# Nodes in runs of 32 on the partitions, maxima spread by one product, and the first split of x before the second cast

## The diff under test

Node 32p + n now lies on partition p as tile n, where it was node 128n + p; the adjacency is laid out on the host to match. The load of wn0 moves from the queue of SP to that of ScalarE. The maxima are spread in one product: VectorE multiplies the identity by the column of maxima (`set_apart`), a product of ones with this diagonal puts all 128 maxima on every partition, and each partition takes its own maximum. ScalarE splits x for block 0 before it casts block 1; VectorE casts block 0 before the scales are made and splits its half of block 0 right after them.

```diff
-        by_node = lambda t: t.rearrange("(n p) d -> p n d", p=P)
+        by_node = lambda t: t.rearrange("(p n) d -> p n d", p=P)
...
-            sp.dma_start(turned[:, 0:D], wn0).then_inc(wn0_in, 16)
...
+            act.dma_start(turned[:, 0:D], wn0).then_inc(wn0_in, 16)
...
-            for n in range(EARLY):
+            cast(0)
+            act.wait_ge(scale_ready, 1)
+            split_x(0)
+            for n in range(1, EARLY):
                 cast(n)
-            act.wait_ge(scale_ready, 1)
             for s in range(GROUPS):
                 for c in range(CHUNKS):
-                    if s == 0:
+                    if s == 0 and c:
                         split_x(c)
...
-            def turn_peaks(cols, n):
-
-                pe.wait_ge(peaks_ready, n)
-                for k, col in enumerate(cols):
-                    mm = pe.matmul(ps[0:1, MA, k * P:(k + 1) * P], bound[:, col:col + 1], ident[:], start=True, stop=True)
-                mm.then_inc(peaks_turned, 1)
-
             def spread_peaks(count, n):
 
-                pe.wait_ge(row_ready, n)
-                pe.matmul(ps[:, MB, 0:count], ones[0:1, :], brow[0:1, 0:count], start=True, stop=True).then_inc(spread, 1)
+                pe.wait_ge(apart_ready, n)
+                pe.matmul(ps[:, MB, 0:count * P], ones[:], apart(n)[:, 0:count, :].rearrange("p k i -> p (k i)"),
+                          start=True, stop=True).then_inc(spread, 1)
...
                     if g == LAST and jg == 3:
-                        pe.wait_ge(g1_copied, LAST)
-                        turn_peaks((2,), 2)
-                    if g == LAST and jg == 4:
                         pe.wait_ge(u_copied, LAST)
                         spread_peaks(1, 2)
...
             pass3_part(1, most, 0)
-            pe.wait_ge(g1_copied, GROUPS)
-            turn_peaks((3,), 3)
-            pass3_part(2, most, 0)
             pe.wait_ge(u_copied, GROUPS)
             spread_peaks(1, 3)
+            pass3_part(2, most, 0)
             pass3_part(3, most, 0)
...
+            def set_apart(cols, n):
+
+                if n == 1:
+                    dve.wait_ge(consts_ready, 4)
+                else:
+                    dve.wait_ge(spread, n - 1)
+                for k, col in enumerate(cols):
+                    ins = nc.vector.tensor_scalar(apart(n)[:, k, :], ident[:], bound[:, col:col + 1], None, ALU.mult)
+                ins.then_inc(apart_ready, 1)
+
             def make_scales(first, count, n):
 
-                dve.wait_ge(peaks_turned, n)
-                nc.vector.tensor_reduce(brow[0:1, 0:count], ps[0:1, MA, 0:count * P].rearrange("p (k i) -> p k i", k=count),
-                                        AX.X, ALU.max).then_inc(row_ready, 1)
                 dve.wait_ge(spread, n)
+                link(nc.vector.tensor_reduce(widened[:, 0:count], ps[:, MB, 0:count * P].rearrange("p (k i) -> p k i", k=count),
+                                             AX.X, ALU.max))
...
-            nc.vector.tensor_reduce(bound[:, 0:1], peaks[:, 0:4], AX.X, ALU.max).then_inc(peaks_ready, 1)
-            link(make_scales(0, 2, 1))
+            link(nc.vector.tensor_reduce(bound[:, 0:1], peaks[:, 0:4], AX.X, ALU.max))
+            dve.wait_ge(bound_ready, 1)
+            set_apart((0, 1), 1)
+            cast(0)
+            make_scales(0, 2, 1)
+            split_x_lo(0)
...
-        np.asarray(adj).reshape(GROUPS, GW, CHUNKS, GT, P).transpose(0, 2, 4, 3, 1)).reshape(NCHUNK, P, CW)
+        np.asarray(adj).reshape(P, GROUPS, GT, P, CHUNKS, GT).transpose(1, 4, 3, 5, 2, 0)).reshape(NCHUNK, P, CW)
```

More of the change, by code:

```diff
@@ L110, in graph_layers @@
         bound = sb("bound", [P, 5], F32)
-        brow = sb("brow", [P, 4], F32)
+        widened = sb("widened", [P, 2], F32)
         clamped = sb("clamped", [P, 4], F32)
@@ L126, in graph_layers @@
         rstd = sb("rstd", [P, GT], F32)
-        odd = sb("odd", [P, 1], F32)
         general = sb("general", [1, 1], I32)
@@ L146, in graph_layers, with apart @@
         words = a8[:].rearrange("p g t i -> p (g t i)").bitcast(U32)
+        def apart(n):
+            space = turned[:, 2 * D:4 * D] if n == 1 else hidden[:, 0:2 * D] if n == 2 else turned[:, 0:2 * D]
+            return space.rearrange("p (k i) -> p k i", k=2)
         x_in = [sem(f"x_in{q}") for q in range(4)]
@@ L155, in graph_layers @@
         dve_chain = sem("dve_chain")
-        peaks_ready = sem("peaks_ready")
-        peaks_turned = sem("peaks_turned")
-        row_ready = sem("row_ready")
+        apart_ready = sem("apart_ready")
         spread = sem("spread")
         scale_ready = sem("scale_ready")
+        eps_ready = sem("eps_ready")
         x_hi = sem("x_hi")
@@ L165, in graph_layers @@
         looked = sem("looked")
-        odd_ready = sem("odd_ready")
-        odd_turned = sem("odd_turned")
         pass1_done = sem("pass1_done")
@@ L319, in group_std @@
                 act.wait_ge(var_ready, s + 1)
+                act.wait_ge(eps_ready, 1)
                 nc.scalar.activation(std2[:], mv[:, :, 1], ACT.Sqrt, bias=eps4_sx, scale=4.0).then_inc(std_ready, 1)
@@ L509, in _ @@
             pe.wait_ge(consts_ready, 4)
-            pe.wait_ge(bound_ready, 1)
-            turn_peaks((0, 1), 1)
             spread_peaks(2, 1)
@@ L583, in _ @@
                 if t == FLAG_TURN_AT:
-                    pe.wait_ge(odd_ready, 1)
-                    pe.matmul(ps[0:1, MA, 0:P], odd[:], ident[:], start=True, stop=True).then_inc(odd_turned, 1)
+                    spread_peaks(1, 4)
                 pass3_part(t, most, 0)
@@ L621, in link @@
                 dve.wait_ge(dve_chain, steps[0])
+            def set_apart(cols, n):
[6 more added lines that the diff above has]
+                ins.then_inc(apart_ready, 1)
             def make_scales(first, count, n):
-                dve.wait_ge(peaks_turned, n)
-                nc.vector.tensor_reduce(brow[0:1, 0:count], ps[0:1, MA, 0:count * P].rearrange("p (k i) -> p k i", k=count),
-                                        AX.X, ALU.max).then_inc(row_ready, 1)
                 dve.wait_ge(spread, n)
+                link(nc.vector.tensor_reduce(widened[:, 0:count], ps[:, MB, 0:count * P].rearrange("p (k i) -> p k i", k=count),
+                                             AX.X, ALU.max))
                 cols = slice(first, first + count)
-                link(nc.vector.tensor_scalar(clamped[:, cols], ps[:, MB, 0:count], 2.0 ** -36, 2.0 ** 100, ALU.max, ALU.min))
+                link(nc.vector.tensor_scalar(clamped[:, cols], widened[:, 0:count], 2.0 ** -36, 2.0 ** 100, ALU.max, ALU.min))
                 link(nc.vector.tensor_scalar(expo[:, cols], clamped[:, cols].bitcast(I32), EXP_MASK, None, ALU.bitwise_and))
+                nc.vector.tensor_scalar(scale[:, cols].bitcast(I32), expo[:, cols], -1.0,
+                                        float((2 * 127 + SPLIT_EXP) * EXP_ONE), ALU.mult, ALU.add).then_inc(scale_ready, 1)
                 link(nc.vector.tensor_scalar(inv[:, cols].bitcast(I32), expo[:, cols], float(SPLIT_EXP * EXP_ONE), None,
                                              ALU.subtract))
-                return nc.vector.tensor_scalar(scale[:, cols].bitcast(I32), expo[:, cols], -1.0,
-                                               float((2 * 127 + SPLIT_EXP) * EXP_ONE), ALU.mult, ALU.add)
             looks = [0]
@@ L657, in cast, with split_x_lo @@
                                       saturate=False).then_inc(cast_dve, 1)
+            def split_x_lo(c):
+                dve.wait_ge(x_hi, c + 1)
+                tiles = slice(c * GT, (c + 1) * GT)
+                nc.vector.scalar_tensor_tensor(xparts[:, tiles, D:2 * D], rows[:, tiles, :], scale[:, 0:1],
+                                               xparts[:, tiles, 0:D], ALU.mult, ALU.subtract).then_inc(x_lo, 1)
             def norm_stats(s):
@@ L711, in _ @@
             nc.vector.tensor_scalar(eps4_sx, scale[:, 0:1], scale[:, 0:1], 4 * EPS, ALU.mult, ALU.mult
-                                    ).then_inc(scale_ready, 1)
-            for n in range(EARLY):
+                                    ).then_inc(eps_ready, 1)
+            for n in range(1, EARLY):
                 cast(n)
@@ L716, in _ @@
                 for c in range(CHUNKS):
[L717 to L721, removed]
+                    if s == 0 and c:
+                        split_x_lo(c)
                     n = s * CHUNKS + c
@@ L768, in _ @@
             link(ins)
-            nc.vector.tensor_reduce(bound[:, 2:3], peaks[:, 0:LAST], AX.X, ALU.max).then_inc(peaks_ready, 1)
-            make_scales(2, 1, 2).then_inc(scale_ready, 1)
+            link(nc.vector.tensor_reduce(bound[:, 2:3], peaks[:, 0:LAST], AX.X, ALU.max))
+            set_apart((2,), 2)
+            make_scales(2, 1, 2)
             dve.wait_ge(cast_act, NCHUNK)
@@ L776, in _ @@
             copy_u(LAST)
-            peak_g1(LAST, bound[:, 3:4]).then_inc(peaks_ready, 1)
-            make_scales(3, 1, 3).then_inc(scale_ready, 1)
```

(9 more changed lines are left out.)

## The program it belongs to

```python
x1 = layernorm(x + (x + adj @ x))

def layer(h, w_self, w_neigh):
    return relu(h @ w_self.T + (adj @ h) @ w_neigh.T)

h = layer(x1, w_self_0, w_neigh_0)
out = layernorm(x1 + layer(h, w_self_1, w_neigh_1))
```

## Where the time went without the edit

| | before |
|---|---|
| profiled execution | 409.87 us |
| its span | 408.1 us |
| mean granted TensorE clock | 0.993 |
| TensorE busy | 375.8 us (92%) |
| VectorE busy | 237.3 us (58%) |
| ScalarE busy | 114.6 us (28%) |
| chain that ended last: PE, DMA, DVE, ACT | 79%, 9%, 7%, 2% |
| loads of the adjacency | 64 of 1024 KB |
| loads of x | 4 of 512 KB |

### Its profile

One profiled execution on the slowest core, in us unless ns is written; L12 is line 12 of the kernel. 1 busy time (PEld: TensorE's weight loads), 2 busy tenths in 40 slices (PEclk: granted clock), 3 DMA queues, 4 the chain that ended last, 5 costly groups with the idle time before them and its releaser, 6 DMA issues.

```text
span 408.1 us, 7144 instructions
## 1 busy us (share of the span) xinstructions
PE 375.8 (92%) x2816; PEld 279.6 (69%) x2816; DVE 237.3 (58%) x683; ACT 114.6 (28%) x165; POOL 0.9 (0%) x8
## 2 busy tenths in 40 slices
PE   0496899999999999999999999999999999999992
PEld 0284667667587776867854764554888888888882
DVE  3755445262442625336242588834369999999985
ACT  1763345344344354253311311014110000001000
POOL 0000000000000000000000000000000000000000
PEclk9998999999999999999999999999999999999998
DMA  9999998999899897997500000000330000100010
GB/s 252 399 413 360 349 389 343 413 328 373 317 364 414 328 391 302 373 382 307 221 26 0 2 2 0 0 2 0 104 104 27 2 28 26 29 2 27 27 34 22
DMA packets 23536, 76.28 MB, mean 187 GB/s; under 512 B 1488, under 2 KB 14288, under 8 KB 15312
## 3 DMA queue, kind: packets, MB, share of 16 engines
q1 hardware_dynamic: 19280, 73.73, 47.7%
q10 hardware_dynamic: 4224, 2.10, 1.7%
HBM read 71.63 MB, written 4.19 MB: 186 GB/s over the span
## 4 chain that ended last, share of the span: by engine, by line
PE 79%; DMA 9%; DVE 7%; ACT 2%; SPq 2%; issue 1%; DVEq 0%
PE ps L562 27%; PE ps L488 24%; PE ps L452 20%; DMA stage<-in_adj_t 9%; PE ps L505 4%; PE ps L479 2%; PE ps L472 1%; ACT a L313 1%; DVE rows L691 1%; DVE a L655 1%; DVE stats L667 1%; SPq L237 1%; DVE rows L663 1%; PE ps L463 1%; DVE rows L664 1%
## 5 line engine op out<-in xcount | busy, mean ns | idle before, releaser
L452 PE MATMUL ps<-xparts,a 128*128 128x256 f16 x1024 | 122.1, 277 | 11.4 <-ACT a L313 4.5
L452 PEld LDWEIGHTS ps<-xparts,a 128*128 128x128 fp8e4 x1024 | 100.4, 99 | 34.2 <-ACT a L313 9.6
L488 PE MATMUL ps<-a,gparts 128*128 128x512 fp8e4 x512 | 116.4, 379 | 0.0
L562 PE MATMUL ps<-stage,a 128*128 128x256 f16 x1024 | 112.8, 273 | 0.3 <-DVE rows L815 0.3
L562 PEld LDWEIGHTS ps<-stage,a 128*128 128x128 fp8e4 x1024 | 99.8, 98 | 12.8 <-DVE rows L815 0.6
L488 PEld LDWEIGHTS ps<-a,gparts 128*128 128x128 f16 x512 | 49.8, 98 | 55.7 <-issue 3.1
L313 ACT ACTIVATE a<-stage 128x1024 fp8e4<-128x1024 int32 x64 | 67.0, 1053 | 47.8 <-DMA stage<-in_adj_t 47.8
L655 DVE CAST a<-stage 128x1024 fp8e4<-128x1024 int32 x64 | 43.6, 688 | 61.7 <-DMA stage<-in_adj_t 61.3
L815 DVE SCALAR_TENSOR_TENSOR rows<-ps,inv,rows 128x128 f32<-128x128 f32 x128 | 44.5, 348 | 4.1 <-PE ps L562 4.0
L407 ACT ACTIVATE std<-mv,cols 128x1 f32<-128x1 f32 x32 | 9.4, 294 | 95.8 <-DVE mv L828 95.8
L649 DVE TENSOR_TENSOR stage<-stage,a 128x2048 uint32<-128x2048 uint32 x14 | 32.1, 2291 | 0.2
(11 more groups left out here) (65 smaller groups left out, 193.6 us busy)
## 6 DMA issues: line engine op xcount, KB each, us to landing
stage<-in_adj_t SPq DMA_DIRECT2D x64, 1024.0 KB, 6.9
rows<-in_x SPq DMA_DIRECT2D x4, 512.0 KB, 5.6
x_dram<-rows ACTq DMA_DIRECT2D x8, 256.0 KB, 9.6
out<-rows SPq DMA_DIRECT2D x7, 256.0 KB, 2.3
out<-rows SPq DMA_DIRECT2D x4, 64.0 KB, 1.9
w1t_sb<-in_w_t SPq DMA_DIRECT2D x1, 128.0 KB, 9.8
turned<-in_wn SPq DMA_DIRECT2D x1, 64.0 KB, 5.7
wn0t_sb<-in_wn_t SPq DMA_DIRECT2D x1, 64.0 KB, 10.2
```

The costliest lines, as they stand in the source:

```text
L452: mm = pe.matmul(sums1[:, t, :], a8[:, s, j, t * P:(t + 1) * P], xparts[:, j, :], start=(j == 0 and t % 2 == 0), stop=(j == TILES - 1), sk ...
L488: mm = pe.matmul(ps[:, acc_bank(g), :], gparts[:, j, part * D:(part + 1) * D], a8[:, g, j, :], start=(first and j == jg * GT and part == 0 ...
L562: mm = pe.matmul(ps[:, P3_BANKS[t % 4], part * 2 * D:(part + 1) * 2 * D], a8[:, t // GT, j, (t % GT) * P:(t % GT + 1) * P], g1parts[:, j, ...
```

## On the chip

Faster: a run takes 0.79% less time than it did.

The changed kernel took 405.37 us (403.98 to 405.64, 5 runs), the kernel before 408.14 us (407.41 to 409.12, 5 runs). The ratio is 0.9921 with a 95% interval of 0.9896 to 0.9946, that is 3.2 us less (2.2 to 4.2); the medians lie 2.8 us apart. The profiled execution after took 405.64 us, its span is 403.9 us, against 409.87 us and 408.1 us. Single executions of the kernel before ranged from 406.45 to 412.30 us in the later measurements, so the 4.2 us between the two profiled spans need not all be the change's.

What follows compares the result with a forecast made beforehand. Memory arrivals were taken to pace the kernel until about 85 us, TensorE from there. Start terms 2.3 + 0.2 + 0.7 = 3.2 us and 1.0 us for products gave 408.7 - 3.2 - 1.0 = 404.5 us, range 402.5 to 406.8.

Steps and rivals of the forecast that it cites:

- Step 1: Loads at the start: x in 4 KB runs at the adjacency's rate saves 2.3 us, wn0 leaving the queue about 0.2 us.
- Step 2: Start of pass 1: first buffer released sooner closes 0.7 us of hole; TensorE starts some 4 us earlier, 3.2 us counted.
- Step 3: Later on TensorE's path: product turning maxima into a row goes at two places, with the break around it about 1.0 us.
- The rival of the prediction: Group 0: TensorE waits before blocks, drops to its lower clock, 3.54 us a block; kernel about 411 us; slower 0.06.

## Looking back

### Why the time fell, and why the sum of the prediction was right only in total

The kernel became 3.2 us faster (ratio 0.9921, 0.9896 to 0.9946; 408.14 to 405.37 us). The forecast was 404.5 us in a range of 402.5 to 406.8, 4.2 us less: 3.2 us from an earlier start and 1.0 us from products taken off TensorE's path. The total came out well, and that is in part luck: the first term was much too large, the second too small, and 0.5 us at the end of the kernel, which nobody foresaw, helped.

**The main cause is the new way of spreading the maxima, which the prediction took for the small term.** With that part alone put into the old kernel the time fell by 2.4 us (ratio 0.9940, 0.9914 to 0.9966). With all the rest of the front alone (layout, order of casts and splits, queue of wn0) it fell by 0.3 us (ratio 0.9993, 0.9965 to 1.0021), which can't be told from nothing.

**Step 1, x at the adjacency's rate, 4 x 0.57 = 2.3 us saved, and 0.2 us for wn0. Mis-sized.** The rate did rise. TensorE's stretches list DMA as the last two numbers (share, GB/s). Before:

```profile
2.00:4.00 2.00, 0.00 (x0) 1.00 1.01 302
4.00:9.00 5.00, 0.00 (x0) 1.00 1.17 293
```

and with the change:

```profile
2.00:4.00 2.00, 0.00 (x0) 1.00 0.83 223
4.00:9.00 5.00, 0.00 (x0) 1.00 1.03 408
```

From 4 to 9 us 293 GB/s became 408, but the start was slower, 223 for 302 GB/s. The old layout with the load of wn0 on ScalarE's queue also showed 223 GB/s from 2 to 4 us, so that slow start isn't the layout's alone. The first block of x came 0.8 us later, at 5.23 us, and between four blocks there are only three intervals to shorten: 1.81 us became 1.26 us, the pace of VectorE's reductions of 1.22 us. So the reductions ended 0.8 us earlier, and the first block of the adjacency was cast 1.0 us earlier (11.54 for 12.53 us), not 2.5. The page "DMA: Bandwidth & Descriptors" of the Trainium skill (Specifications) gives 512 B as the size from which a transfer reaches line rate; the trace disagrees for this load, whose 512 B runs moved at 293 GB/s where 4 KB runs moved at 408.

**Step 2, a hole of 0.7 us before the fourth block closed, and TensorE some 4 us earlier, of which 3.2 us were counted. Wrong as a gain of the whole kernel.** The estimate for the first product itself was good: it came 3.63 us behind the first cast, where 3.5 was forecast and 5.08 it had been, and pass 1 started 2.4 us earlier. The hole was less than closed. Before, the fourth block was cast 8.71 us behind the first:

```profile
21.24 1.06 ACT L313 ACTIVATE a<-stage 128x1024 fp8e4<-128x1024 int32 x1 [1.78 <-DMA stage<-in_adj_t]
```

and with the change 8.30 us behind it (19.84 us), so the stream was 1.4 us ahead there, not 3.2. With the whole change but the old order of casts and splits pass 1 started 1.7 us later than with it, and the ratio is the same, 0.9919 for 0.9921, to within 1.6 us.

The step that failed is that "an earlier stream and an earlier first split move everything behind them". Pass 1 takes eight groups of eight blocks, and before TensorE is busy without a break (from about 110 us, not from 85) lie groups 1 to 3, which wait for the stream of the adjacency. Between the casts of block 0 and block 31 of the adjacency there were 90.3 us before, 89.4 us with the change and 91.6 us with the layout alone: 2.88 to 2.95 us a block, where two blocks without a hole between them are 2.48 us apart. So the stream has holes, 12 to 15 us of them in these 31 steps, and they differ from profile to profile: group 3 ended between 106.5 and 110.5 us in eight profiles, and neither the layout nor the order of casts explains when. In the changed kernel TensorE waited 7.6 us for casts by ScalarE from 14 to 110 us, where before it waited 4.5 us: part of its lead turned into waits. What share of the front's gain lives through this is not settled. The front alone gained 0.3 us (from 0.9 us lost to 1.4 us gained); the whole change against the spread alone, 0.9921 to 0.9940, is 0.8 us, give or take 1.5. What makes the holes was not tried.

**Step 3, the products taken off TensorE's path: about 1.0 us. Right in kind, too small.** From the end of the last group of pass 1 to the last product of pass 3 all four kernels with the old pair of products took 194.1 us, and all four with the new product 192.7 us: 1.41 us in every profile. It is 0.6 us at each of the two places around the start of pass 3 where maxima are spread, and 0.2 us at the later product for the flag. The prediction counted one dropped product at each place, at its recorded 0.38 us and a break around it, 0.5 us a place. It missed that the product which stays gets cheaper as well: with one column or one row on the stationary side it takes 0.31 us on the chain, the full one 0.22 us, and the products beside a narrow one take about 0.1 us longer. That is why even the product for the flag, of which there is one before and after, gave 0.2 us when it became a full one.

**Not in the sum: 0.5 to 0.7 us at the end.** From VectorE's last operation to the end of the span it is 3.4 us before and 2.7 us after. Before, a load of program on queue 14 falls among the packets of the last store, which then lands in 2.2 us instead of 1.5. It isn't a merit of the change: with 24 waits that cost nothing added at the start of VectorE's program, and nothing else, the load moved away and the end became 2.7 us. The new spread has ten or eleven instructions more on VectorE (847 or 848 for 837), with the same effect. The Trainium skill, page "CRC Debugging" (Comparing the Two Runs), also calls queue 14 the one of the DMAs that refill the sequencers with instructions; the trace agrees, it lists that queue as "instruction". The moved load can cost something where it lands: with the added waits VectorE's closing operations started 0.36 us later behind the last product, so that of the 0.7 us 0.3 us were left, and in the changed kernel 0.2 us were lost in the same stretch, so 0.5 us were left (last product to end 7.6 us before, 7.1 us after; 6.9 us with the spread alone). That the moved load causes these delays is likely from the times, and was not tried. Whoever changes a kernel can win or lose this much by chance.

The two profiles of the whole change differ by 4.2 us: 2.3 us up to the end of group 3, which this change can't be credited with on one profile, 1.4 us in the products, 0.5 us at the end. For the spread alone 1.4 + 0.7 = 2.1 us are explained, and it measured 2.4 us (1.4 to 3.5); for the whole change 1.4 + 0.5 = 1.9 us of the 3.2 us measured (2.2 to 4.2). The remainder of about a microsecond may be the front's or the spread of the measurements.

**The rival of the prediction, TensorE waiting and dropping to its lower clock, did not happen.** Although TensorE waited before single blocks of group 0, for 0.17 and 0.56 us, each took 1.92 us, and the granted clock from 17 to 37 us was 1.00. In the kernel before it was 0.92 there: the last block of group 0 came behind 2.03 us of idle and took 3.54 us, at the lower level of 1.2 GHz. So the changed kernel had no such loss in group 0 of this profile.

### What to carry to other kernels

An earlier start is worth what is left of it where the pace changes hands: follow the lead from stage to stage up to the first stretch without idle time before it goes into a sum, and compare several profiles there, since a stage paced by loads moves by itself. On the path of TensorE count each small helper product by what it takes on the chain and by what its neighbours lose, not by its recorded length, and where one product with full 128 x 128 weights can stand for two narrow ones, try it. Look at what lies behind the last product in both profiles, and ask whether a program load sits in it before crediting the difference to the change.

### What the runs showed of the hardware

- A float32 product with a stationary side of one column (128 moving columns) or one row (one moving column) took 0.31 us on the chain, and one with a full 128 x 128 side and 128 moving columns 0.22 us; the products beside the narrow one took about 0.1 us longer in all.
- Loads of program run beside the data while the kernel runs: the page of the profile lists 23 packets on queue 8 and 9 on queue 14. In the three profiles in which one packet of 8 KB on queue 14 fell into the last store, the end behind VectorE's last operation was 3.4 or 3.5 us, in the five others 2.7 us. Twelve instructions more on VectorE (849 for 837) moved it away.
- From 4 to 9 us, while x was loaded, runs of 512 B moved at 293 GB/s and runs of 4 KB at 408 GB/s.
